# A transformer block over 32 batches on one core: the batch loop of every engine is written out

**Profile.** How to read it: one execution, slowest core, us unless ns; L and a number is a source line. 1 busy time by engine, 2 the same in 40 slices (tenths; PEclk the granted TensorE clock), 3 DMA queues, 4 the chain that set the end, 5 groups by cost and what they waited for, 6 DMA issues and landing times.

```text
span 542.7 us, 18564 instructions
## 1 busy us (share of the span) xinstructions
PE 515.7 (95%) x5333; PEld 422.6 (78%) x5334; DVE 462.7 (85%) x2062; ACT 436.2 (80%) x1604; POOL 397.2 (73%) x650
## 2 busy tenths in 40 slices
PE   6699999999999999999999999999999999999984
PEld 3578888878888887888888788888878888788662
DVE  3688989988898998889899888889988888998744
ACT  2488888888888898888889888888988888898831
POOL 3433588777788877778887777878877777886654
PEclk9799999999999999999999999999999999999989
DMA  5111121112112111111211111111111211110000
GB/s 155 39 40 35 29 50 42 38 42 48 39 38 48 39 39 41 46 43 34 48 44 34 42 45 48 29 48 48 29 44 44 48 33 45 48 24 26 22 21 19
DMA packets 66157, 22.71 MB, mean 42 GB/s; under 512 B 35923, under 2 KB 65622, under 8 KB 66134
## 3 DMA queue, kind: packets, MB, share of 16 engines
q1 hardware_dynamic: 65174, 21.71, 16.3%
q10 hardware_dynamic: 960, 0.72, 0.4%
HBM read 14.16 MB, written 8.26 MB: 41 GB/s over the span
## 4 chain that ended last, share of the span: by engine, by line
PE 87%; issue 3%; POOL 2%; DVE 2%; ACT 2%; DMA 2%; SPq 1%; POOLq 0%; DVEq 0%; ACTq 0%
PE turned_and_heads L1017 16%; PE scores L960 16%; PE misc_bank L1080 12%; PE turned_and_heads L1003 11%; PE qk_bank L978 7%; PE qk_bank L979 5%; PE qk_bank L980 5%; PE misc_bank L946 4%; PE misc_bank L947 3%; PE misc_bank L948 3%; PE misc_bank L1053 2%; PE misc_bank L1023 2%; PE misc_bank L1051 1%; DMA w_raw<-in_w_qkv_t 1%; ACT probs L327 1%
## 5 line engine op out<-in xcount | busy, mean ns | idle before, releaser
L327 ACT ACTIVATE probs<-scores,neg_max 128x256 f32<-128x256 f32 (+1 forms) x512 | 210.2, 436 | 19.1 <-DVE neg_max L699 18.5
L699 DVE CUSTOM_DVE_ANT_0 scores<-scores,mask 128x256 f32<-128x256 f32 (+1 forms) x512 | 165.1, 388 | 7.5 <-PE scores L960 4.4
L488 POOL TENSOR_TENSOR probs<-probs,inv_sum 128x512 f32<-128x512 f32 x126 | 108.8, 885 | 11.5 <-DVE inv_sum L715 11.5
L327 ACT ACTIVATION_READ_ACCUMULATOR probs<-scores,neg_max 128x1 f32 x512 | 113.2, 221 | 0.0
L356 ACT COPY pt<-turned_and_heads 128x512 f32<-128x512 f32 x128 | 75.2, 588 | 40.4 <-PE turned_and_heads L1003 40.2
L960 PE MATMUL scores<-qk 64*128 64x256 f32 (+1 forms) x1024 | 103.1, 337 | 1.7 <-ACT probs L327 0.4
L1017 PE MATMUL turned_and_heads<-pt,vals 128*64 128x256 f32 (+1 forms) x1024 | 98.5, 335 | 0.2
L960 PEld LDWEIGHTS scores<-qk 64*128 64x128 f32 x1024 | 85.6, 190 | 10.9 <-issue 4.5
L1017 PEld LDWEIGHTS turned_and_heads<-pt,vals 128*64 128x64 f32 x1024 | 64.4, 138 | 34.5 <-issue 12.7
L709 DVE TENSOR_TENSOR qk<-qk_bank,pe 128x512 f32<-128x512 f32 x128 | 85.9, 671 | 5.7 <-PE qk_bank L980 5.5
L978 PE MATMUL qk_bank<-xt_hi,w_hi 128*128 128x256 f32 x256 | 82.1, 321 | 5.0 <-DVE qk L709 3.2
(11 more groups left out here) (95 smaller groups left out, 909.1 us busy)
## 6 DMA issues: line engine op xcount, KB each, us to landing
x_in<-in_x SPq DMA_DIRECT2D x32, 128.0 KB, 2.3
x_res<-in_x SPq DMA_DIRECT2D x32, 128.0 KB, 2.1
out_x<-x SPq DMA_DIRECT2D x32, 128.0 KB, 1.9
x_rows<-x_blocks SPq DMA_DIRECT2D x124, 32.0 KB, 2.0
xt<-x_rows SPq DMA_DIRECT2D x31, 128.0 KB, 2.0
w_raw<-in_w_qkv_t SPq DMA_DIRECT2D x2, 256.0 KB, 4.8
w_raw<-in_w_qkv_t ACTq DMA_DIRECT2D x1, 256.0 KB, 4.3
pe<-pe_table SPq DMA_DIRECT2D x1, 256.0 KB, 6.3
```

The source lines that it names most:

```text
L327: ins = nc.scalar.activation(probs[k][j][:, h, lo:hi], s_bank[j][:, h, lo:hi], ACT.Exp, bias=neg_max[k][j][:, i:i + 1], scale=-1.0, accum_ ...
L488: ins = nc.gpsimd.tensor_tensor(some, some, inv, ALU.mult)
L699: ins = nc.vector.tensor_tensor_reduce(some, some, mask[:, t * P:2 * P], -1.0, HIGHEST, ALU.add, ALU.min, neg_max[k][j][:, i:i + 1])
```

**Old kernel.**

| what | value |
|---|---|
| median of 3 runs | 543.62 us (542.81 to 544.3) |
| profiled execution: its time, its span | 544.46 us, 542.7 us |
| instructions in the span | 18564 |
| PE, PEld busy | 515.7 us (95%), 422.6 us (78%) |
| DVE, ACT, POOL busy | 462.7 (85%), 436.2 (80%), 397.2 us (73%) |
| granted TensorE clock, mean | 0.985 of full speed |
| chain that ended last | PE 87%, issue 3%, POOL 2%, DVE 2%, ACT 2%, DMA 2% |
| instruction queues (q8 and q14) | 11 and 12 packets, 0.18 and 0.10 MB |
| data queue q1 | 65174 packets, 21.71 MB, 16.3% of the 16 engines' span |

**Task.**

```python
x = x + layernorm(attention(layernorm(x), Wqkv, Wo))
x = x + layernorm(ffn(layernorm(x), weight, aux1, aux2, bias))

def attention(x, Wqkv, Wo):
    q, k, v = split(einsum('bte,fe->btf', x, Wqkv))      # 8 heads of 64
    q, k = q + pe, k + pe                                # sine and cosine table
    scores = einsum('bhtd,bhsd->bhts', q, k) / sqrt(D)
    probs = softmax(where(causal, scores, -inf))
    heads = einsum('bhts,bhsd->bhtd', probs, v)
    return einsum('btf,ef->bte', heads, Wo)

def ffn(x, weight, aux1, aux2, bias):
    return tanh(x @ weight @ aux1 @ aux2 + bias)
```

**Patch.** The loops are gone. Every engine's stream has the slots of all batches written out, in the same order, and `half` and `parity` are numbers in all of them, so every count in a wait and every address is a number at build time. No operation, buffer, wait or order of work is otherwise altered. `exists`, `is_first` and `is_below` now decide on numbers in all slots.

```diff
@@ all_slots: TensorE, VectorE, ScalarE, GpSimd
             for b in range(0, 4):
                 for k in range(2):
                     slot(Batch(b // 2, b % 2, B), k)
-            with eng.Fori(2, B // 2 - 1) as half:
-                for parity in range(2):
-                    for k in range(2):
-                        slot(Batch(half, parity, B), k)
-            for k in range(2):
-                slot(Batch(B // 2 - 1, 0, B), k)
+            for b in range(4, B - 1):
+                for k in range(2):
+                    slot(Batch(b // 2, b % 2, B), k)
             end()
@@ SyncE
-            with sp.Fori(2, B // 2 - 2) as half:
-                for parity in range(2):
-                    for k in range(2):
-                        slot(Batch(half, parity, B), k)
+            for b in range(4, B - 4):
+                for k in range(2):
+                    slot(Batch(b // 2, b % 2, B), k)
```

**Effect.**

| what | before | after |
|---|---|---|
| median | 543.21 us (542.48 to 544.3, 4 runs) | 535.69 us (534.53 to 536.08, 4 runs) |
| profiled execution: its time, its span | 544.46, 542.7 us | 535.58, 533.3 us |
| weight load of the bias matmul, batch 3's slot to batch 29's | 75.45 to 485.46: 410.01 us | 72.90 to 476.08: 403.18 us |

What follows compares the result with a forecast made beforehand. The prediction took TensorE, busy 95% of the span, to set the end; dropping the loop would save 9.6 us at 15.40 us a batch, taken as about 9 us: 543.6 to 534.6 us, range 532.0 to 540.0 us.

Steps and rivals of the forecast that it cites:

- The comparison of loop batches with written-out ones: On TensorE, loop batches of 16.01 and 15.53 us were set against batches written out before the loop, 15.40 and 15.56 us.
- the sum: TensorE saves 31.54 - 30.80 = 0.74 us per two-batch loop iteration, 9.6 us over 13 iterations.
- If all 26 loop batches take 15.40 us ... 9.6 us: On TensorE, every loop batch shrinks to 15.40 us, saving 9.6 us; at 15.56 us a batch, only 5.5 us.
- the entry to the loop: The written-out batch right before the loop takes 15.56 us; engines entering the loop there was the reason to prefer 15.40 us.
- The change takes away the loop's branch and the computing of wait counts in registers: On every engine, branch and register counts go, while matrix work, order and buffers stay; about 9 us less.
- the idle times called "issue": TensorE idles 0.29 and 0.32 us before a scores load and yn's turning, in an iteration's first batch, ended by no other engine.
- The rival, that every added fetch stops TensorE for 0.29 us (557 us): Some 80 added code fetches each stop TensorE 0.29 us: 23 us more against 9 saved; chance of slower 0.05.
- Start-up and end untouched: The kernel's start-up and end, outside the loop batches, were claimed to stay unchanged.

**Why the prediction was right, and where it was not.**

The main cause of the 7.5 us: in the loop, counts of waits are computed in registers, and at a few places on the ring ScalarE, VectorE, GpSimd, VectorE, TensorE that arithmetic stood behind the wait that ends last. It cost 0.49 us in the first batch of each of 13 iterations on the three other engines and 0.07 us a batch on TensorE, 6.4 + 1.8 = 8.2 us. New stops in the written-out code took about 1.1 us of that back. What is left, 7.1 us, is near the 6.8 us that went away between the same step of TensorE in batch 3 and in batch 29 (410.01 us before, 403.18 us after; called "between the marks" below). With the loops and branches all left in place and only the order of waits changed at four places, the long batch fell from 16.01 to 15.46 us and the kernel from 542.8 to 537.2 us; with everything written out but two branches put into each pair of batches, it stayed at 536.6 us.

- **The comparison of loop batches with written-out ones** was the right thing to go by. In the sum I took 31.54 us an iteration in the loop against 2 x 15.40 us; written out, it came to 2 x 15.46 us in the undisturbed batches. It gave the direction and most of the size, without the mechanism. That the forecast of 534.6 us came within 1.1 us of the measured 535.7 us is partly luck: the loop gave 2.8 us less than the sum said, and the start-up, which I had held unchanged, gave some tenths more.
- **"If all 26 loop batches take 15.40 us ... 9.6 us"** is the term that was mis-sized: 6.8 us went between the marks, 2.8 us less. About 1.5 us of this gap is the batch itself (0.06 us x 26). The 15.40 us came from batch 2 (and batch 30, at the end, is as short), where neighbours' work is missing: in batch 2 there is no feed-forward norm of an older batch, in batch 30 no norm of x for a newer one. There the turning of yn stands 0.13 to 0.14 us after the last qk load (57.31 after 57.18 us); in full batches it waits for GpSimd's yn and stands 0.24 us after it. Batch 3, at 15.56 us, was rightly left out, but for a wrong reason: I blamed the entry to the loop, and its extra 0.15 us, ahead of the output projection of the attention (L1080), is there in the kernel without a loop too (15.53 us). With the branches put into the written-out code batch 3 takes 15.39 us, so the extra time does not belong to the batch's own work; its cause is open.
- **The rest of the gap, 1.3 us, is stops** in six of the 26 batches of the kernel after, of 0.10 to 0.36 us each. One of them, the 0.15 us of batch 3, stands in the kernel before too, so about 1.1 us is new; in the loop all iterations but the first took the same time within 0.03 us. Three of GpSimd's operations come 0.29 to 0.30 us late. At yn (a batch of 15.75 us) and at xn (15.72 us) the delay reaches TensorE, at ffn_n it is hidden. At yn, where the usual gap before it is 0.15 us, GpSimd's timeline of the kernel after reads:

```profile
191.97 0.69 POOL L464 TENSOR_TENSOR y_rstd<-y_var_eps,half_power 128x2 f32<-128x2 f32 x1
193.11 0.61 POOL L471 TENSOR_TENSOR yn<-x,y_moments 128x256 f32<-128x256 f32 x1 [0.44 <-POOL y_rstd L464]
```

The kernel in which TensorE and SyncE alone kept their loops has the same late instructions, in the same three batches; its timeline of GpSimd at yn:

```profile
193.37 0.69 POOL L473 TENSOR_TENSOR y_rstd<-y_var_eps,half_power 128x2 f32<-128x2 f32 x1
194.50 0.61 POOL L480 TENSOR_TENSOR yn<-x,y_moments 128x256 f32<-128x256 f32 x1 [0.44 <-POOL y_rstd L473]
```

A stop that sticks to an instruction, in two programs, and is absent where GpSimd loops, points to the fetching of its code. Two numbers agree with that. Counted from the start of GpSimd's stream as compiled, the three late instructions stand at places 324, 452 and 708, which are 128 and 256 apart, in both programs alike. And with the three engines other than TensorE written out, the instruction queue that grew moved 0.36 MB in 44 packets, 8.2 KB each: 64 bytes an instruction, if a packet holds 128 of them. It is still argued, from where they stand: the places 196, 580 and 836, equally far apart, show no such delay of an operation, and no run took the fetching away. The longest stop (15.81 us) is another thing: ScalarE waits 0.4 us for the transfer that brings the turned x, once between the marks. The cause of the three small ones (0.15, 0.15 and 0.10 us) is open.
- **"The change takes away the loop's branch and the computing of wait counts in registers"** named two causes in one breath, and only the second cost a time that the runs show. Nor did most of the time come from TensorE's own stream, as the idle times called "issue" made me think: TensorE written out alone gave 2.1 us, the other three without it 6.5 us.
- **The rival, that every added fetch stops TensorE for 0.29 us (557 us)**, was rightly held small. The packets of the instruction queues grew from 23 to 89, near the 100 I had reckoned with, and all new stops together cost about 1.1 us, those that stick to an instruction of GpSimd 0.6 us of it. The Trainium skill, page Advanced Engine Details and Errata, section ISA Cache, gives the line in which code is cached as 16 KB, 256 instructions, and as configurable per engine. The queue that grew when TensorE alone was written out moved 0.72 MB in 44 packets, 16.4 KB each, which agrees; the other queue's packets are half as large, 8.2 KB (0.37 MB in 45), which the page's figure alone would not give.
- **Start-up and end untouched**: held for the end, where both kernels take 57.2 us behind the second mark. Before the first mark the profiled pair differs by 2.5 us, and over six kernels that mark lies between 72.9 and 77.6 us, at 72.9 to 73.85 us where the mean granted clock of the execution was 0.991 or 0.992, and at 74.12, 75.45 and 77.61 us with 0.988, 0.985 and 0.983. At equal clock the spans before and after differ by about 7 us. Whether the change has a part in the clock of the start-up, no run shows.

The Trainium skill gives about 51 ns for a plain branch and about 108 ns for a compare-and-branch (Advanced Engine Details and Errata, Control Flow Timing). No row here has a branch's duration. With two branches in each pair of written-out batches the usual batch takes 15.46 to 15.49 us, against 15.46 us without them, so that all but at most 0.03 us of whatever they cost is hidden.

**What to carry to other kernels.**

When an operation has several waits and their counts are expressions of a loop register, ask last for the one that ends last, and use the expressions once before it: the arithmetic then runs while the engine waits anyway. Look at the compiled stream afterwards, since the compiler may put the last wait on an instruction ahead of the operation. The new order of waits alone brought 5.5 of the 7.5 us here, with a program a quarter of the size to fetch (23 packets, not 89). An idle time called "issue" in a loop isn't proof that the engine is slow itself: compare the same place, measured from a fixed mark, on all engines, in the first and second half of the loop's body. And where a kernel holds both looped and written-out batches, take for the comparison one in which all neighbours' work is present.

**What was not expected of the hardware.**

- Two register operations between a met wait and its operation cost 0.22 us on GpSimd (together with one instruction that only waits) and 0.18 us on VectorE (each of two steps of arithmetic); one cost 0.07 us on TensorE. The engine's timeline shows no row for them, only a later start.
- Branches on four engines in each pair of batches changed the usual batch by at most 0.03 us (15.46 to 15.49 us, against 15.46 us). One in three of that kernel's batches had stops of 0.1 to 0.4 us, which the written-out kernel has in fewer (six of 26), and both take the same time over 26 batches within 0.6 us.
- Writing the code out has a price that follows the position in the code: three of GpSimd's instructions come about 0.29 us late, the same ones in two programs, and they stand 128 and 256 instructions apart.
